# Audio frames, gated recurrence and 4-bit feed-forward: set-up over two transfer queues, constant products on TensorE, and another order of the first sixteen and last fourteen steps

**Profile.** One profiled execution on the slowest core, in us unless ns is written; L12 is line 12 of the kernel. 1 busy time (PEld: TensorE's weight loads), 2 busy tenths in 40 slices (PEclk: granted clock), 3 DMA queues, 4 the chain that ended last, 5 costly groups with the idle time before them and its releaser, 6 DMA issues.

```text
span 1139.2 us, 19033 instructions
## 1 busy us (share of the span) xinstructions
PE 1046.9 (92%) x6408; PEld 760.5 (67%) x6408; DVE 1033.1 (91%) x1988; ACT 969.6 (85%) x1480; POOL 540.2 (47%) x277
## 2 busy tenths in 40 slices
PE   5989999999999999999999999999999999996555
PEld 3656776777667767677677767776777677774444
DVE  2536999999999999999999999999999999999985
ACT  2478999999999899999999899999999899988523
POOL 0123554546455554555456554555456454644432
PEclk8898999999999999999999999999999999988676
DMA  1100011020111101020111011020111011101111
GB/s 44 50 7 26 19 42 36 29 65 19 60 35 60 35 25 54 26 69 18 61 35 60 18 36 60 23 65 25 61 34 55 23 36 35 35 19 33 34 34 51
DMA packets 49299, 44.17 MB, mean 39 GB/s; under 512 B 3504, under 2 KB 49203, under 8 KB 49203
## 3 DMA queue, kind: packets, MB, share of 16 engines
q1 hardware_dynamic: 49203, 42.95, 12.0%
HBM read 12.27 MB, written 30.67 MB: 38 GB/s over the span
## 4 chain that ended last, share of the span: by engine, by line
PE 57%; ACT 28%; issue 10%; DVE 4%; DMA 1%; POOL 0%; SPq 0%; ACTq 0%; DVEq 0%; POOLq 0%
PE work L514 14%; PE work L503 11%; PE hbank L479 8%; PE hbank L427 8%; PE work L528 5%; PE work L525 4%; ACT centred L722 4%; ACT L704 3%; ACT out_sb L749 3%; ACT quant_t L729 2%; ACT resid L674 2%; ACT ga L714 2%; PE hbank L472 2%; ACT ga L697 2%; ACT L714 2%
## 5 line engine op out<-in xcount | busy, mean ns | idle before, releaser
L1316 POOL TENSOR_TENSOR rstd<-var_eps,minus_half 117x4 f32<-117x4 f32 x64 | 121.5, 1898 | 341.2 <-DVE var_eps L1032 341.2
L514 PE MATMUL work<-normed,gate_w 128*128 128x468 f32 x512 | 247.1, 587 | 19.2 <-ACT gx L697 12.7
L503 PE MATMUL work<-frames_t,w_centred 128*128 128x468 f32 x512 | 239.8, 593 | 0.9 <-ACT frames_t L664 0.7
L1332 POOL TENSOR_TENSOR scaled<-centred,factor 117x1024 f32<-117x1024 f32 x63 | 171.3, 2719 | 82.6 <-DVE factor L1062 82.6
L1309 POOL TENSOR_TENSOR ratio<-cum 128x936 f32<-128x936 f32 x64 | 150.5, 2352 | 70.1 <-DVE cum L980 70.1
L525 PEld LDWEIGHTS work<-w_mean,frames_t 128*117 128x117 f32 x1024 | 138.7, 185 | 63.4 <-issue 62.1
L479 PE MATMUL hbank<-f_hi,quant_t 128*117 128x256 f32 x504 | 143.3, 318 | 13.7 <-ACT quant_t L729 13.1
L749 ACT ACTIVATE out_sb<-hbank,mean_out 117x256 f32<-117x256 f32 x256 | 109.3, 491 | 39.1 <-PE hbank L479 35.1
L528 PE MATMUL work<-inv_d_col,squares 128*117 128x1 f32 x1024 | 142.4, 243 | 0.0
L1295 POOL TENSOR_TENSOR rstd<-var,minus_half 117x4 f32<-117x4 f32 x64 | 93.2, 1456 | 90.7 <-DVE var L961 90.6
L503 PEld LDWEIGHTS work<-frames_t,w_centred 128*128 128x128 f32 x512 | 91.7, 197 | 63.3 <-issue 59.9
(11 more groups left out here) (134 smaller groups left out, 2232.6 us busy)
## 6 DMA issues: line engine op xcount, KB each, us to landing
out_dram<-out_sb SPq DMA_DIRECT2D x63, 468.0 KB
raw<-x_dram SPq DMA_DIRECT2D x15, 708.0 KB
raw<-x_dram SPq DMA_DIRECT2D x4, 177.0 KB
out_dram<-out_sb SPq DMA_DIRECT2D x4, 117.0 KB
ratio<-L_tok_W_dram SPq DMA_DIRECT2D x1, 256.0 KB, 2.7
rec<-L_ffn_weight_dram SPq DMA_DIRECT2D x1, 256.0 KB
gate_w<-L_attn_ig_w_dram SPq DMA_DIRECT2D x8, 4.0 KB, 1.9
gate_w<-L_attn_ag_w_dram SPq DMA_DIRECT2D x8, 4.0 KB, 1.6
```

Source lines behind the costliest of these rows:

```text
L503: last = mm(o[:, 0:UNIT], w_centred[:, k, m * P:(m + 1) * P], frames_t[:, q % 2, :, 2 * k:2 * k + UNIT // 2], start=(k == 0), stop=(k == 1))
L514: mm(o[:, 0:UNIT], gate_w[:, g, k, :], normed[:, row.parity, k, u * UNIT:(u + 1) * UNIT], start=True, stop=True).then_inc(signal, 1)
L1316: g.tensor_tensor(rstd2[:, :], var_eps[:, :], minus_half[0:TILE, :], ALU.pow).then_inc(rstd2_done, 1)
L1332: g.tensor_tensor(scaled.rearrange("p t (b c) -> p (t b) c", c=BW), centred.rearrange("p t (b c) -> p (t b) c", c=BW), factor[:, :].unsque ...
```

**Timings so far.**

- time, median of 3 runs: 1136.54 us (1133.47 to 1141.22)
- profiled execution: time, span: 1140.93 us, 1139.2 us
- granted clock, mean: 0.959
- TensorE matmul busy: 1046.9 us (92%)
- VectorE busy: 1033.1 us (91%)
- ScalarE busy: 969.6 us (85%)
- GpSimd busy: 540.2 us (47%)
- transfers: 44.17 MB, mean 39 GB/s

**Computes.**

```python
def reference(x, tok_W, tok_b, a_param, ig_w, ig_b, ag_w, ag_b, weight, bias, delta_w, delta_act):
    # frames of 256 samples, hop 64, under a Hann window, projected to 256 columns
    frames = x[:, arange(256)[None, :] + arange(num_frames)[:, None] * 64] * hanning(256)
    h = einsum('bnf,fh->bnh', frames, tok_W) + tok_b
    # gated linear recurrence over time on the normalised rows
    n = layernorm(h)                                  # eps 1e-5, no weights
    gate_x = sigmoid(block_linear(n, ig_w, ig_b))     # 8 blocks of 32 x 32
    gate_a = sigmoid(block_linear(n, ag_w, ag_b))
    log_a = -8.0 * gate_a * softplus(a_param)
    normed_x = n * gate_x * sqrt(maximum(1 - exp(2 * log_a), 1e-7))
    p = cumprod(exp(log_a), axis=time)
    p_prefix = maximum(concatenate([1, p[:-1]]), 1e-7)
    h = h + p_prefix * cumsum(normed_x / p_prefix, axis=time)
    # feed-forward with 4-bit block quantisation (blocks of 32) of both factors
    x_q = mxfp4_pseudo_quant(layernorm(h), delta_act)
    w_q = mxfp4_pseudo_quant(weight, delta_w)
    return h + einsum('bsd,od->bso', x_q, w_q) + bias
```

**Modification.** The constants and the first audio are issued over two queues: ScalarE's queue now takes the identity matrix and the first audio of units 0 and 1, and the other one takes the rest, with the feed-forward weights and bias ahead of the gate biases and gate weights. The one semaphore for seven constants is split in three: the identity, three transfers for the tokens, three others. TensorE runs ten matmuls on a tile filled with 1.0 before it waits for the identity, and four more behind the sum of the token bias; their result in `hbank` is read by nobody. VectorE prepares the token weights before it waits for ScalarE's set-up, and rounds the feed-forward weights before the first statistics. The lists `opening` and `closing` of TensorE, ScalarE, VectorE and GpSimd hold the same tasks in another order, and the order of bank fills follows TensorE's. The loop of steps 16 to 65 keeps its order. `block_pow` has one more wait, for the last rounding of the unit before.

The diff, cut to its core:

```diff
 OPENING_FILLS = [
-    ("audio", 0), ("proj0", 0), ("proj1", 0), ("audio", 1), ("proj0", 1), ("proj1", 1), ("audio", 2),
-    ("rstd", 0), ("proj0", 2), ("proj1", 2), ("audio", 3), ("rstd", 1), ("gate0", 0), ("gate1", 0),
-    ("gate3", 0), ("proj0", 3), ("proj1", 3), ("audio", 4), ("rstd", 2), ("gate2", 1), ("gate1", 1),
...
+    ("audio", 0, 1), ("proj0", 0), ("proj1", 0), ("audio", 2), ("proj0", 1), ("proj1", 1), ("proj0", 2),
+    ("rstd", 0), ("proj1", 2), ("gate1", 0), ("gate0", 0), ("audio", 3), ("gate3", 0), ("rstd", 1),
...
 CLOSING_FILLS = [
     ("gate2", 56), ("proj0", 60), ("quant", 51), ("proj1", 60), ("audio", 61), ("rstd", 59), ("gate0", 57),
-    ("gate1", 58), ("gate2", 58), ("gate0", 58), ("gate3", 59), ("proj0", 61), ("quant", 52), ("proj1", 61),
...
+    ("gate1", 58), ("gate2", 58), ("gate3", 59), ("gate0", 58), ("proj0", 61), ("quant", 52), ("proj1", 61),
+    ("rstd", 60), ("gate3", 58), ("gate0", 59), ("audio", 62), ("gate2", 59), ("gate1", 59), ("proj0", 62),
...
+WARM_FIRST, WARM_SECOND = 10, 4
...
+        warm = scaled[:, 0, :].bitcast(BF16)
...
+        ident_in = sem("ident_in")
+        tokens_in = sem("tokens_in")
         consts_in = sem("consts_in")
+        warm_set = sem("warm_set")
         raw_first = [sem(f"raw_first_{q}") for q in range(UNITS)]
         gate_bias_in = sem("gate_bias_in")
         ffn_in = sem("ffn_in")
@@ -287,7 +291,10 @@
 
         block = ctx.enter_context(nc.Block())
 
-        N_CONSTS = 7
+        N_TOKENS, N_CONSTS = 3, 3
+
+        def first_audio(q):
+            return bass.AP(x.tensor, 2 * q * P * (ROWS - 1), [[P, ROWS], [P * (ROWS - 1), 2], [1, 192]])
 
         def steps(opening, body, closing):
 
@@ -326,16 +333,16 @@
         @block.sync
         def _(sp):
             with nc.allow_non_contiguous_dma(reason="a few small vectors, once"):
-                sp.dma_start(w_stage[:, :, :], tok_w.rearrange("(k p) d -> p k d", p=P)).then_inc(consts_in, 16)
-                sp.dma_start(small(0, 2), hann.rearrange("(k p) -> p k", p=P)).then_inc(consts_in, 16)
-                sp.dma_start(small(2, 4), tok_b.rearrange("(k p) -> p k", p=P)).then_inc(consts_in, 16)
+                sp.dma_start(w_stage[:, :, :], tok_w.rearrange("(k p) d -> p k d", p=P)).then_inc(tokens_in, 16)
+                sp.dma_start(small(0, 2), hann.rearrange("(k p) -> p k", p=P)).then_inc(tokens_in, 16)
+                sp.dma_start(small(2, 4), tok_b.rearrange("(k p) -> p k", p=P)).then_inc(tokens_in, 16)
                 sp.dma_start(small(4, 6), a_param.rearrange("(k p) -> p k", p=P)).then_inc(consts_in, 16)
                 sp.dma_start(small(6, 7), delta_act.rearrange("(a b) -> a b", a=1).broadcast_to([P, 1])).then_inc(consts_in, 16)
-                sp.dma_start(ident[:, :], ident_d).then_inc(consts_in, 16)
                 sp.dma_start(fd[:, :, :], delta_w.rearrange("(k p) b -> p k b", p=P)).then_inc(consts_in, 16)
-                for q in range(UNITS):
-                    src = bass.AP(x.tensor, 2 * q * P * (ROWS - 1), [[P, ROWS], [P * (ROWS - 1), 2], [1, 192]])
-                    sp.dma_start(raw[:, 0, 2 * q:2 * q + 2, :], src).then_inc(raw_first[q], 16)
+                for q in range(2, UNITS):
+                    sp.dma_start(raw[:, 0, 2 * q:2 * q + 2, :], first_audio(q)).then_inc(raw_first[q], 16)
+                sp.dma_start(fw[:, :, :], ffn_w.rearrange("(k p) d -> p k d", p=P)).then_inc(ffn_in, 16)
+                sp.dma_start(b_rows[:, :], ffn_b.rearrange("(a d) -> a d", a=1).broadcast_to([3, D])).then_inc(ffn_in, 16)
                 sp.dma_start(gate_b[:, 0, :], ig_b.rearrange("(k g) c -> (g c) k", k=HALVES)).then_inc(gate_bias_in, 16)
                 sp.dma_start(gate_b[:, 1, :], ag_b.rearrange("(k g) c -> (g c) k", k=HALVES)).then_inc(gate_bias_in, 16)
                 sp.wait_ge(gates_cleared, 1)
@@ -343,8 +350,6 @@
                     for blk in range(BLOCKS):
                         at, k = BW * (blk % 4), blk // 4
                         sp.dma_start(gate_w[at:at + BW, g, k, at:at + BW], w[blk, :, :]).then_inc(gates_in, 16)
-                sp.dma_start(fw[:, :, :], ffn_w.rearrange("(k p) d -> p k d", p=P)).then_inc(ffn_in, 16)
-                sp.dma_start(b_rows[:, :], ffn_b.rearrange("(a d) -> a d", a=1).broadcast_to([3, D])).then_inc(ffn_in, 16)
 
             def load(row, _):
 
@@ -393,11 +398,21 @@
         def _(pe):
             mm = nc.tensor.matmul
 
-            pe.wait_ge(consts_in, 16 * N_CONSTS)
-            pe.wait_ge(inv_d_set, 1)
-            for k in range(HALVES):
-                last = mm(work[BANKS - 1][:, 0:1], inv_d[:, :], small(2 + k, 3 + k), start=(k == 0), stop=(k == 1))
-            last.then_inc(mean_b_sum, 1)
+            def busy_until(count):
+
+                for _ in range(count):
+                    mm(hbank[:, 3, :], warm[:, 0:P], warm[:, :], start=True, stop=True)
+
+            def mean_of_bias():
+                pe.wait_ge(tokens_in, 16 * N_TOKENS)
+                pe.wait_ge(inv_d_set, 1)
+                for k in range(HALVES):
+                    last = mm(work[BANKS - 1][:, 0:1], inv_d[:, :], small(2 + k, 3 + k), start=(k == 0), stop=(k == 1))
+                last.then_inc(mean_b_sum, 1)
+
+            pe.wait_ge(warm_set, 1)
+            busy_until(WARM_FIRST)
+            pe.wait_ge(ident_in, 16)
...
             def opening():
-                on(audio, 0); on(project, 0, 0, 1); on(audio, 1); on(stats, 0, 0, 1); on(project, 1, 0)
-                on(stats, 0, 2, 3); on(project, 1, 1); on(audio, 2); on(spread_rstd, 0); on(stats, 1, 0, 1)
-                on(project, 2, 0); on(stats, 1, 2, 3); on(project, 2, 1); on(audio, 3); on(spread_rstd, 1)
-                on(stats, 2, 0); on(gate, 0, 0, 1)
...
+                on(audio, 0); on(audio, 1)
+                mean_of_bias()
+                busy_until(WARM_SECOND)
+                on(project, 0, 0, 1); on(audio, 2); on(project, 1, 0); on(stats, 0, 0, 1, 2, 3); on(project, 1, 1)
+                on(project, 2, 0); on(stats, 1, 0); on(spread_rstd, 0); on(stats, 1, 1, 2, 3); on(project, 2, 1)
+                on(gate, 0, 1, 0); on(stats, 2, 0); on(audio, 3); on(stats, 2, 1); on(gate, 0, 3)
+                on(spread_rstd, 1); on(gate, 0, 2); on(project, 3, 0); on(stats, 2, 2)
                 turn_ffn_weights()
-                on(gate, 0, 3); on(stats, 2, 1); on(project, 3, 0); on(stats, 2, 2, 3); on(project, 3, 1)
-                on(audio, 4); on(spread_rstd, 2); on(stats, 3, 0); on(gate, 1, 2, 1, 3); on(stats, 3, 1)
-                on(gate, 0, 2); on(project, 4, 0); on(stats, 3, 2, 3); on(project, 4, 1); on(audio, 5)
...
+                on(feed_forward, 55, 0); on(spread_rstd, 63); on(turn_h2, 57, 0); on(feed_forward, 55, 1)
+                on(turn_h2, 57, 1); on(bias, 56, 1); on(gate, 61, 0); on(gate, 62, 3); on(gate, 63, 3)
+                on(gate, 62, 0); on(bias, 57, 0); on(turn_quant, 56); on(feed_forward, 56, 0); on(bias, 57, 1)
+                on(gate, 62, 1); on(feed_forward, 56, 1); on(turn_h2, 58, 0, 1); on(gate, 63, 1); on(gate, 62, 2)
+                on(turn_quant, 57); on(gate, 63, 0); on(feed_forward, 57, 0); on(bias, 58, 0)
+                on(feed_forward, 57, 1); on(gate, 63, 2); on(turn_h2, 59, 0, 1); on(turn_quant, 58); on(bias, 58, 1)
+                on(feed_forward, 58, 0, 1); on(turn_h2, 60, 0, 1); on(bias, 59, 0); on(turn_quant, 59)
+                on(bias, 59, 1); on(bias, 60, 0); on(feed_forward, 59, 0, 1); on(bias, 60, 1); on(turn_h2, 61, 0, 1)
+                on(bias, 61, 0); on(turn_quant, 60); on(bias, 61, 1); on(feed_forward, 60, 0, 1)
+                on(turn_h2, 62, 0, 1); on(turn_quant, 61); on(feed_forward, 61, 0); on(bias, 62, 0)
+                on(feed_forward, 61, 1); on(turn_h2, 63, 0, 1); on(turn_quant, 62); on(bias, 62, 1); on(bias, 63, 0)
+                on(feed_forward, 62, 0, 1); on(bias, 63, 1)
...
             f = nc.scalar.activation
+            act.dma_start(ident[:, :], ident_d).then_inc(ident_in, 16)
+            for q in range(2):
+                act.dma_start(raw[:, 0, 2 * q:2 * q + 2, :], first_audio(q)).then_inc(raw_first[q], 16)
             act.wait_ge(consts_in, 16 * N_CONSTS)
 
...
-                on(audio_copy, 0); on(residual, 0, 0); on(square, 0, 0); on(residual, 0, 1); on(square, 0, 1)
...
+                on(audio_copy, 0); on(audio_copy, 1); on(residual, 0, 0); on(square, 0, 0); on(residual, 0, 1)
+                on(square, 0, 1); on(audio_copy, 2); on(residual, 1, 0); on(square, 1, 0); on(residual, 1, 1)
+                on(square, 1, 1); on(residual, 2, 0); on(square, 2, 0); on(residual, 2, 1); on(square, 2, 1)
+                on(sigmoid, 0, 1); on(audio_copy, 3); on(sigmoid, 0, 0, 3, 2); on(sigmoid, 1, 2); on(residual, 3, 0)
...
-            dve.wait_ge(consts_in, 16 * N_CONSTS)
-            v.tensor_copy(ident_bf[:, :], ident[:, :])
-            dve.wait_ge(act_setup, 6)
-            v.tensor_scalar(small(14, 16), small(10, 12), 1.0, None, ALU.add).then_inc(dve_setup, 1)
-
```

(88 more changed lines are left out.)

243 lines of the change are left out of this document (89 added, 154 removed), and 25 rows, old and new, of tables (CLOSING_FILLS, OPENING_FILLS).

**Estimate beforehand.** TensorE was taken to pace the start and VectorE the end, with both nearly full in the middle. Gains of 1.5 + 9 + 5 + 5 = 20.5 us took 1136.5 to 1116 us, range 1103 to 1129 us.

**Outcome.** Change in run time: +0.97%.

| kernel | median us | lowest to highest | ratio to before, 95% interval |
|---|---|---|---|
| before | 1136.37 | 1133.47 to 1141.22 | |
| after | 1148.38 | 1145.30 to 1150.31 | 1.0097 [1.0069, 1.0125] |

The changed kernel is slower by 1.0%, some 11 us; 1116 us was forecast. The profiled execution took 1150.13 us, its span is 1148.3 us. First the page of the kernel after: busy time of the engines, and from the 40 slices the ones of VectorE and of the granted clock.

The account below looks back on a forecast made before the run.

Parts of the forecast that it names:

- The middle only shifts: Middle of the kernel, VectorE and TensorE both nearly full: the change leaves it alone, so it moves in time without gain.
- The end: Stretches from 1040 to 1120 us: VectorE idle 12.7 us; other units' work between dependent rounding and turning steps recovers 5 us.
- The clock, 9 us: Before 40 us: constant products hold TensorE at 2.4 GHz from the first projection on, giving back about 9 us.
- The first projection, 1.5 us earlier: Start: first audio some 3 us earlier on a second queue, but projection also behind second audio unit, so 1.5 us counted.
- The rounding of the feed-forward weights: Start: moved before the first statistics, where VectorE is busy 0.23 us of ten, taking it out of later steps.
- From 80 to 120 us: VectorE idle 15.5 of 40 us, clock 0.87: the new order fills a third of the idle time, 5 us.
- The start together, 15.5 us: Start's gains before the middle: 1.5 us first projection, 9 us clock, 5 us from 80 to 120 us.
- The other side, 1142 us: Both ends: cross-engine waits and half clock eat the start's 10.5 us, add 5; slower by over 1% was given 0.04.

**Why the prediction was wrong.**

**The main cause.** The new order of the last fourteen steps costs about 12 us; the rest of the change together costs nothing that the runs show. With the old order put back there alone, the kernel took 1136.69 us against 1136.74 for the kernel before and 1148.38 for the changed one. It costs most of them from 945 to 1050 us, where the kernel before had VectorE busy 102.8 of 105 us and the changed one 91.2. VectorE does its tasks in the order of its list, and the new list puts it, at several places, in front of a task whose input isn't there: 13.1 us of waits for other engines in that stretch, against 1.9. Lines of the trace show one such place. Kernel after, VectorE at 957 us (start us, us, line, what, idle ahead and what ended it):

```profile
957.01 0.15 DVE L1083 TENSOR_SCALAR inv_pow<-amax_y 117x32 int32<-117x32 int32 x1
958.69 0.43 DVE L1041 BATCH_NORM_STATS2 bn<-hbank 117x6 f32<-117x256 f32 x1 [1.53 <-PE hbank L442]
959.03 0.24 DVE L1090 SCALAR_TENSOR_TENSOR factor<-inv_pow,two_over_2d,rstd 117x32 f32<-117x32 f32 x1
...
959.53 1.18 DVE L1035 TENSOR_TENSOR_SCAN rec<-ratio,rec,gx 128x468 f32<-128x468 f32 x1
```

The factor of a block (0.24 us at 959.03) and the scan at 959.53 stand behind a statistic that waits 1.53 us for rows still to be turned. With three kinds of such waits undone (VectorE's block statistics behind ready work, ScalarE's centring of two units earlier, one running sum later) the waits fell to 6.5 us and the time to 1142.99 us, 4 of the 11 us (ratio 1.0062, interval 1.0040 to 1.0084, against 1.0097, 1.0069 to 1.0125). That is the part of the mechanism that has its own run. That the rest goes by waits too is argued from the traces.

Step by step:

- *"The middle only shifts"*: right. It runs 2.9 to 3.2 us ahead of the kernel before all the way to 940 us.
- *The end: VectorE is idle 12.7 us from 1040 to 1120 us, a new order recovers 5.* This step failed, and by 17 us. The stretch was rightly read, and the last part is in fact fuller: from 1050 us to the end VectorE is idle 16.4 us instead of 19.8, some 3 us of the 5. But the gain was counted where the idle time was, and the price stands ahead of it, in a stretch that the forecast left out: from 945 to 1050 us the kernel before had VectorE idle 2.2 us and the changed one has it idle 13.8. A list that is full can only lose from another order, and the change reorders those steps as well.
- *The clock, 9 us.* The forecast had the constant products hold the clock at full from the first projection on, and the slow stretches given back. This came out in small part. The first eight projection matmuls took 3.98 us instead of 5.98; eight at full clock took 3.39 in the run with the first projection moved ahead. In four other traces of kernels with the same opening they took 4.9 to 5.2 us: there the clock rose at 5.2 to 5.9 us, behind the first ten products, fell again at 8.6 to 9.3 us, after some 3 us in which TensorE waited for the first audio, and rose at 22.3 to 23.0 us. TensorE then waits another 6 us for the second audio, and no product fills these waits. And the slow stretches moved: it is at half from 27.7 to 34.5 and from 37.9 to 44.7 us, right in and behind the grouped one-column products that the new order makes of the statistics, and the mean from 20 to 45 us is 0.73 in the kernel before and in the changed one. In the four other traces it is 0.87 to 0.89, and their middle starts only 1.4 to 1.7 us earlier. So the term of 9 us was oversized, and what TensorE gains that early reaches the middle in small part only.
- *The first projection, 1.5 us earlier.* It came 6.7 us later, at 19.55 instead of 12.87 us. The second audio, behind which it now stands, was in only at 16.3 us. That it costs little is shown by the run that put the first projection ahead of that audio: it started 7.0 us earlier, and the middle 1.1 us.
- *The rounding of the feed-forward weights moves ahead of the first statistics, into VectorE's idle time.* It was priced at nothing, and this step failed too. VectorE starts on the weights at 21.9 us and takes the first statistics at 31.35 us, where the kernel before took them at 28.70. In the run with the first projection 7.0 us earlier VectorE waited for these weights and their bias until 21.75 us, took the first statistics at 31.21 us, and TensorE waited 3.70 us for that. So by its trace the rounding set the pace there; no run put it back to show what it costs.
- *From 80 to 120 us VectorE fills a third of its idle time, 5 us.* This happened, and more: 34.29 us busy instead of 24.52. The kernel makes up for its late first statistics there.
- *The start together, 15.5 us.* 3.2 us of lead stand at the middle, against a trace of the kernel before that is itself some 4 us above the median, and 1.4 us (-0.6 to 3.3) in the time.
- *The other side, 1142 us: tasks wait across engines, the clock falls to half in the gaps, both ends lose.* It was the right mechanism for the end, and was held for unlikely (0.04 for slower by over 1%). It let both ends lose, the start as much as its whole gain; the runs show no loss in time from the start and 12 us from the end.

**The clock at the end.** From 1010 to 1050 us the granted clock is 0.68 after and 0.83 before, and TensorE's matmuls of the end, 801 in both kernels, occupy 148.1 us instead of 136.5. It is tempting to take these 11.6 us for the cause. For the most part they are not: with constant products before TensorE's waits the clock there was 0.87, above the old order's, VectorE was busy no longer (30.86 of 40 us), and the time was 1145.56 us. With the same products in the old order it was 1137.21, so 8.4 of 12 us are left at a raised clock. Some 3 to 5 us can be the clock's; the runs don't bound it more closely, as the clock of the old order rose further, to 0.96, and the products take TensorE's time. With the old order put back the clock was 0.81 from 1010 to 1050 us, and the time was that of the kernel before. With the three kinds of waits undone it was 0.83 without any product.

The clock is either 1.2 or 2.4 GHz in these traces: their records have half and full, and nothing between. The Trainium skill, page "TensorE: Matmul & The Clock Gate", section "Part 1: The HAM clock gate (the "warmup" mystery)", says the same, and that the slow level is the default from which activity releases it. The traces agree: their first record of full clock comes behind matmuls, at 18.1 us in the kernel before and at 20.9 us in the changed one, and the constant products at the end took the clock from 0.68 to 0.87.

**What stays open.** Of the 11 us, 4 were brought back by undoing named waits and some 3 to 5 can be the clock's, and these two overlap. From 945 us to the end VectorE's tasks also take more time, 173.1 us against 168.9 with the old order put back, which no run explains. VectorE does 3.0 us less from 945 to 1010 us even with the three waits undone; which tasks of the four lists do that was not isolated. One engine's old list within the new end wasn't tried.

**What to carry to other kernels.**

Where a list of tasks in fixed order is changed, price every stretch that the new list touches by what the old one had there, not only the stretch with the gaps: an engine busy 103 of 105 us can only lose, and its idle time of 12.7 us further on was no measure of the gain. Read the new list for tasks that stand ahead of ready work but need another engine's late result, since each of them is a wait on the full engine, here eleven of up to 2.8 us, 13.1 us in all. And before an earlier start or a faster clock at the opening is summed, ask what arrives earlier at the first step of the steady part: 7.0 us at the first projection were worth 1.1 us there, where the trace has TensorE wait for work that the new list had put ahead of the first statistics.

**What was not expected of the hardware.**

- The granted clock can fall while TensorE runs products one column wide, in a row and with no idle time between. The statistics of the audio grouped at three or four parts, TensorE not idle, are followed by half clock in six of eight places of the changed kernel (two gate matmuls from 949.14 us took 1.80 us instead of 1.03). The same grouping made in the steady loop of the kernel before, which also puts the projection later in its step, took 1157.48 us instead of 1136.74 in its one run, with a clock of 0.96 instead of 1.00 from 200 to 945 us and half clock in or behind 22 of its 50 rows of such products. The Trainium skill, page "TensorE: Matmul & The Clock Gate", section "HAM oscillation — how this bites in real kernels", tells of the clock falling while TensorE waits for transfers. The stretch from 29.8 to 43.5 us of the run with the first projection moved begins in a wait of TensorE as in that section, there one of 3.70 us for VectorE. The falls of the changed kernel at 949 and 970 us come with a busy TensorE: its longest wait from 940 to 970 us is 0.3 us. There the measurement decides.
- Setting three such rows of products at the end apart again, with a projection or gates between, did not hold the clock: of the end's falls, those at 949 and 970 us went, and from 978.0 to 988.2 and 1019.0 to 1029.2 us it was at half instead.
- With two queues at work from the start the first audio came 2.4 us earlier (8.73 instead of 11.08 us) and the second only at 16.3 us, while the issue of the feed-forward weights took 6.63 us of the SyncE queue (0.43 us in the kernel before, at 26.6 us). The set-up as a whole was not shorter: ScalarE's began at 9.99 us instead of 5.79, behind the transfer of the quantisation constants.
